# The mean of x taken off by a second TensorE matmul of the turned rows, in place of VectorE's and GpSimd's centring

**Trace summary.** How to read it: one execution, slowest core, us unless ns; L and a number is a source line. 1 busy time by engine, 2 the same in 40 slices (tenths; PEclk the granted TensorE clock), 3 DMA queues, 4 the chain that set the end, 5 groups by cost and what they waited for, 6 DMA issues and landing times.

```text
span 388.8 us, 15416 instructions
## 1 busy us (share of the span) xinstructions
PE 376.8 (97%) x7126; PEld 251.6 (65%) x7126; DVE 269.6 (69%) x276; ACT 104.1 (27%) x255; POOL 88.8 (23%) x100
## 2 busy tenths in 40 slices
PE   8989999999999999999999999999999999999991
PEld 7868766556666666666666666666666666566781
DVE  5997544665648494948557593948576584999976
ACT  2122210401250270143016102601520170025342
POOL 2300030303059311304030402213040304030432
PEclk9999999999999999999999999999999999999996
DMA  7999999999994989898898989898998999600004
GB/s 231 330 361 365 386 386 384 387 384 386 384 386 142 328 250 339 261 329 309 286 313 260 335 274 336 253 339 278 304 312 271 328 277 345 185 4 3 3 3 137
DMA packets 62582, 108.66 MB, mean 280 GB/s; under 512 B 3499, under 2 KB 16428, under 8 KB 62518
## 3 DMA queue, kind: packets, MB, share of 16 engines
q1 hardware_dynamic: 62208, 107.52, 81.8%
q10 hardware_dynamic: 310, 0.15, 0.2%
HBM read 106.35 MB, written 1.31 MB: 277 GB/s over the span
## 4 chain that ended last, share of the span: by engine, by line
PE 86%; SPq 7%; DMA 3%; DVE 2%; issue 0%; ACT 0%
PE psum L836 44%; PE psum L790 41%; SPq L354 6%; DMA ring<-in_adj_dram 3%; PE psum L854 1%; SPq L314 1%; PE psum L864 0%; DVE turned L691 0%; DVE x_all L697 0%; DVE x_all L710 0%; DVE h_sums L729 0%; SPq L301 0%; DVE y_rep L701 0%; ACT turned L509 0%; DVE y_rep L666 0%
## 5 line engine op out<-in xcount | busy, mean ns | idle before, releaser
L625 DVE STREAM_TRANSPOSE turned<-ring 128x1280 f32<-128x1280 f32 (+1 forms) x138 | 198.4, 1498 | 64.8 <-PE psum L836 64.1
L790 PE MATMUL psum<-ring,e_all 128*64 128x256 f32 (+2 forms) x1760 | 179.0, 361 | 1.0 <-DMA ring<-in_adj_dram 1.0
L790 PEld LDWEIGHTS psum<-ring,e_all 128*64 128x64 f32 x1760 | 118.9, 137 | 62.0 <-issue 11.4
L836 PE MATMUL psum<-turned,y_rep 32*64 32x320 f32 (+1 forms) x4416 | 157.9, 433 | 1.0 <-ACT y_rep L457 1.0
L836 PEld LDWEIGHTS psum<-turned,y_rep 32*64 32x64 f32 x4416 | 96.5, 132 | 57.7 <-issue 8.3
L402 POOL TENSOR_TENSOR h_sums<-h_new,h_sums 128x320 f32<-128x320 f32 (+1 forms) x72 | 61.4, 884 | 272.0 <-ACT h_new L470 272.0
L457 ACT COPY y_rep<-y_own 32x256 f32<-32x256 f32 (+2 forms) x152 | 59.5, 391 | 90.6 <-DVE y_own L635 88.8
L470 ACT COPY h_new<-psum 128x320 f32<-128x320 f32 (+1 forms) x72 | 29.3, 433 | 159.2 <-PE psum L836 139.9
L635 DVE STREAM_TRANSPOSE y_own<-psum 128x256 f32<-128x256 f32 (+2 forms) x11 | 4.6, 422 | 42.0 <-PE psum L790 42.0
L625 DVE STREAM_TRANSPOSE ring<-ring 128x1024 f32<-128x1024 f32 (+1 forms) x22 | 28.3, 1352 | 0.1
L836 PE MATMUL psum<-ring,y_rep 32*64 32x256 f32 (+1 forms) x704 | 22.5, 404 | 0.0
(11 more groups left out here) (57 smaller groups left out, 76.2 us busy)
## 6 DMA issues: line engine op xcount, KB each, us to landing
ring<-in_adj_dram SPq DMA_DIRECT2D x160, 512.0 KB, 5.4
ring<-in_adj_dram SPq DMA_DIRECT2D x10, 1024.0 KB, 14.2
ring<-in_adj_dram SPq DMA_DIRECT2D x10, 640.0 KB, 10.3
ring<-in_adj_dram SPq DMA_DIRECT2D x10, 384.0 KB, 7.2
x_all<-in_x_dram SPq DMA_DIRECT2D x5, 256.0 KB, 4.5
out_dram<-x_all SPq DMA_DIRECT2D x2, 384.0 KB, 3.3
out_dram<-x_all SPq DMA_DIRECT2D x2, 256.0 KB, 2.3
ring<-in_constants_dram ACTq DMA_DIRECT2D x1, 96.0 KB, 3.2
```

Of the source, the lines that this page charges most:

```text
L625: nc.vector.transpose(slot(b, k).rearrange("p (m t i) -> p t m i", i=Q, m=GA), of.rearrange("p t (m j) -> p t m j", j=Q)).then_inc(t_ready, 1)
L790: mm = pe.matmul(y_ps(b)[D * c:D * (c + 1), 0:cols], e_all[:, t * D:(t + 1) * D], panels(b)[:, t, cols * c:cols * (c + 1)], start=(t == 0) ...
L836: mm = pe.matmul(h_ps(b, chunk)[g][D * h:D * (h + 1), 0:cols], y_rep[b % 2][rows, m * D:(m + 1) * D], by_half[rows, i, h], start=(m == 0 a ...
```

**Starting point.**

- time, median of 3 runs: 391.07 us (390.12 to 391.13)
- the profiled execution's own time: 390.56 us
- its span in the profile: 388.8 us
- granted TensorE clock, mean: 0.992
- TensorE busy: 376.8 us (97%)
- VectorE busy: 269.6 us (69%)
- ScalarE busy: 104.1 us (27%)
- GpSimd busy: 88.8 us (23%)

**Reference program.**

```python
u = par_u[0] * par_u[1] * (diag_u[:, None] * x[:2048] @ W_u) + x[:2048]
i = par_i[0] * par_i[1] * (diag_i[:, None] * x[2048:] @ W_i) + x[2048:]
e = concatenate([u, i])
h = adj @ (adj.T @ e)
g = (h - mean(h)) * rsqrt(var(h) + 1e-5) * gamma + beta + x
out = layernorm(x + g)                     # over the 64 columns
```

**Change tried.**

`mean_x` on VectorE and the five adds on GpSimd go. A second constant matrix, `fold2`, holds the 64x64 matrix I - 1/64 twice on its diagonal, copied there by VectorE. `embed` multiplies the same turned rows by `fold2` as well, into banks 5 and 6 of PSUM, and `add_e` adds from there; `embed` waits for `e_ready` instead of `e_scaled` before it writes the banks again. In TensorE's list the third embedding moves ahead of the first load of `multiply`, and the fifth ahead of the fourth.

```diff
+        fold2 = first[:, 3396:3396 + P]
+        xc_ps = [bank[5], bank[6]]
...
         @block.gpsimd
         def _(pool):
-            for k in range(NBATCH):
-
-                pool.wait_ge(x_meant, k + 1)
-                e_k = by_panel(e_all[:, k * BATCH * D:(k + 1) * BATCH * D])
-                nc.gpsimd.tensor_tensor(e_k, by_panel(x_batch(k)), on_rows(x_sum[k % 2]), ALU.add).then_inc(x_centred, 1)
-
...
-            act.wait_ge(w_zeroed, 1)
+            act.wait_ge(w_zeroed, 2)
...
+            nc.vector.memset(fold2, 0.0).then_inc(w_zeroed, 1)
             nc.vector.memset(eps, EPS).then_inc(w_zeroed, 1)
...
-            def mean_x(k):
-
-                dve.wait_ge(x_in[k], 16)
-                if k >= 2:
-                    dve.wait_ge(x_centred, k - 1)
-                nc.vector.tensor_reduce(x_sum[k % 2], by_panel(x_batch(k)), AXIS.X, ALU.add).then_inc(x_summed, 1)
-                dve.wait_ge(x_summed, k + 1)
-                nc.vector.tensor_scalar(x_sum[k % 2], x_sum[k % 2], -1.0 / D, None, ALU.mult).then_inc(x_meant, 1)
-
-            mean_x(0)
...
+            dve.wait_ge(const_in, 16)
+            dve.wait_ge(w_zeroed, 1)
+            for h in range(2):
+                at = slice(h * D, (h + 1) * D)
+                nc.vector.tensor_copy(fold2[at, at], fold_sb[at, :]).then_inc(fold_ready, 1)
...
                 dve.wait_ge(e_scaled, k + 1)
-                dve.wait_ge(x_centred, k + 1)
-                e_k = e_all[:, k * BATCH * D:(k + 1) * BATCH * D]
-                nc.vector.tensor_tensor(e_k, e_tmp[k % 2], e_k, ALU.add).then_inc(e_ready, 1)
-
-            mean_x(1)
-            add_e(0)
-            add_e(1)
-            mean_x(2)
-            mean_x(3)
-            add_e(2)
-            mean_x(4)
-            add_e(3)
-            add_e(4)
+                nc.vector.tensor_tensor(e_all[:, k * BATCH * D:(k + 1) * BATCH * D], e_tmp[k % 2], xc_ps[k % 2][:, :],
+                                        ALU.add).then_inc(e_ready, 1)
+
+            for k in range(NBATCH):
+                add_e(k)
...
             def embed(k):
                 pe.wait_ge(xt_ready, k + 1)
                 if k >= 2:
-                    pe.wait_ge(e_scaled, k - 1)
+                    pe.wait_ge(e_ready, k - 1)
                 g = 0 if k * BATCH < NU else 1
                 for j in range(BATCH // 2):
                     at = slice(j * P, (j + 1) * P)
-                    mm = pe.matmul(xw_ps[k % 2][:, at], xt_sb[k % 2][:, at], w2[:, g * P:(g + 1) * P], start=True, stop=True)
+                    pe.matmul(xw_ps[k % 2][:, at], xt_sb[k % 2][:, at], w2[:, g * P:(g + 1) * P], start=True, stop=True)
+                    mm = pe.matmul(xc_ps[k % 2][:, at], xt_sb[k % 2][:, at], fold2, start=True, stop=True)
                 mm.then_inc(xw_ready, 1)
...
-            pe.wait_ge(w_zeroed, 1)
+            pe.wait_ge(w_zeroed, 2)
+            pe.wait_ge(fold_ready, 2)
             embed(0)
             embed(1)
             turn_x(2)
+            embed(2)
             behind(0, 0)
-            embed(2)
             turn_x(3)
             behind(0, 1)
             embed(3)
             turn_x(4)
-            behind(0, 2, 3)
+            behind(0, 2)
             embed(4)
-            behind(0, 4, 5, 6, 7, 8, 9)
+            behind(0, 3, 4, 5, 6, 7, 8, 9)
```

More of the change, by code:

```diff
@@ L81, in gnn_layer @@
         w_mean = stat[:, 4:6]
-        x_sum = [stat[:, 8:16], stat[:, 16:24]]
         c_sum = stat[:, 24:24 + NT]
@@ L163, in gnn_layer @@
         w_ready = sem("w_ready")
-        x_summed = sem("x_summed")
-        x_meant = sem("x_meant")
-        x_centred = sem("x_centred")
+        fold_ready = sem("fold_ready")
         e_scaled = sem("e_scaled")
```

**Estimate beforehand.** TensorE was taken as the bound, never short of work in the first 20 us and 86% of the chain of waits. Second product +4.8 us, less 0.35 us, gave +4.45 us on 391.07: predicted 395.3 us, range 393.0 to 396.8.

**After the run.** The edit cost 0.86% of the run time.

| | before | after |
|---|---|---|
| median of 5 runs each | 390.85 us (390.12 to 391.13) | 394.84 us (392.45 to 395.25) |
| ratio, with its 95% interval | | 1.0086 [1.0049, 1.0123] |
| the profiled execution's own time, span | 390.56, 388.8 us | 392.45, 390.6 us |
| TensorE, VectorE, GpSimd busy | 376.8, 269.6, 88.8 us | 378.7, 265.1, 83.5 us |

The change makes the kernel slower by 3.4 us by the ratio, 1.9 to 4.8 us by its interval. The times after lie in two groups, two of five near 392.6 us and three near 395.1 us; the profiled execution is of the lower group.

The account below looks back on a forecast made before the run.

Parts of the forecast that it names:

- The sum: Whole kernel: second product 4.8 us later, less 0.35 us given back by the wait for adj, +4.45 us on 391.07 us.
- sixteen more passes in the first two embeddings: First two embeddings on TensorE: sixteen new passes priced at the later, faster pace, adding 1.94 us.
- eight more in each of the three later ones: Last three embeddings on TensorE: eight new passes each, 0.97 us per eight, adding 2.91 us.
- third embedding waits for ScalarE's copy: Third embedding, now right behind its turn: TensorE waits for ScalarE's 0.59 us copy, about 0.65 us with the handover.
- a load of adj now stands behind the last embedding: Last embedding: the 0.7 us load now follows it, so VectorE is free 4.8 us later instead of 5.5.
- start of the second product: Second product, after VectorE's turn of y: starts near 30.3 us instead of 25.47 us.
- given back by TensorE's vanished wait for adj at 42.86 us: TensorE's wait for adj at 42.86 us absorbs 0.35 us of the lateness; no later wait could absorb any.
- The step that taking the sums and adds of x off VectorE and GpSimd buys little: Beside embedding: five sums, scalings and adds ran in VectorE's idle time or on GpSimd, so removal buys little; no size given.
- The rival: Embeddings: new passes overlap old ones or fill hidden gaps, second product unchanged or 1 us earlier, about 391.0 us; within 0.3%: 0.08.
- The step that missed: First two embeddings: sixteen old passes slow at 3.21 us, sixteen new ones at the later pace, 1.94 us.

**Why the prediction was right.**

**The main cause.** The change gives TensorE 40 more passes (20 matmuls of two passes) in the first 23 us, where it has hardly any idle time, and every later product waits behind them. The matmuls alone, added to the kernel before with nothing else changed, made it slower by a ratio of 1.0066 [1.0041, 1.009]. With all else of the change in place and only those matmuls left out the ratio was 0.9988 [0.9969, 1.0006]. Between that and the full change (1.0086 [1.0049, 1.0123], and 1.0105 [1.0063, 1.0147] in a second set of executions) lie 3.8 to 4.6 us; 40 passes of 0.112 us are 4.5 us. The traces of the changed kernel with and without those matmuls, both at full pace, say the same: the five embeddings took 4.4 us longer with them.

**Direction and size.** The forecast was slower, 395.3 us, and the median is 394.84 us. The sum was +4.45 us, for passes added ahead of VectorE's turns of adj, and so ahead of the second product, which needs y turned behind them (the first product is that of e and adj, the second the first with the turned block); the ratios give +3.4 and +4.1 us. In the trace of a second execution of the changed kernel, one in which TensorE's passes are slow at first as they are in the trace of the kernel before, the steps can be laid beside it:

| step | forecast | measured |
|---|---|---|
| sixteen more passes in the first two embeddings | 1.94 us | 1.53 us (4.58 in place of 3.05 us) |
| eight more in each of the three later ones | 2.91 us | 2.77 us (0.99, 0.89, 0.89) |
| third embedding waits for ScalarE's copy | 0.65 us | 0.67 us idle, 0.75 with the handover |
| a load of adj now stands behind the last embedding | -0.7 us | -0.66 us |
| later start of the first embedding | none | 0.14 us |
| start of the second product | 25.47 to 30.3 us | 30.06 us |
| given back by TensorE's vanished wait for adj at 42.86 us | 0.35 us | 0.22 us (fourth product 44.74 to 49.11 us) |
| end | +4.45 us | +4.1 us (span 388.8 to 392.9 us) |

So the path and its terms were right beside this execution. The passes were priced too high by 0.55 us in all: 0.97 us is the length of eight passes' row, and eight more cost 0.89 to 0.99 us, while in the first two embeddings full pace came about 0.4 us earlier than in the trace of the kernel before, an estimate from the lengths of their passes.

The step that taking the sums and adds of x off VectorE and GpSimd buys little held: 4.5 and 5.3 us of their work are gone. With that work and without it VectorE's first turn of adj comes 1.43 to 1.44 us after TensorE's first pass behind the last embedding. With the whole change but the second matmuls the median was 0.77 us below the kernel before, and the interval of the ratio does not exclude zero.

For the pace of the new passes the Trainium skill, page "TensorE: Matmul & The Clock Gate", section "LDWEIGHTS (loading the stationary operand)", gives the load of the stationary operand as its columns divided by 1.2, in ns; worked out for 128 columns that is an estimate of 107 ns. The trace, where each pass has its own 128-column load, agrees nearly in the distance from pass to pass at full pace, 112 ns. It does not in the rest: the rows of these loads are 191 ns long in the mean, and slow passes are 213 ns apart.

**The rival**, that the added passes would overlap with others or fill hidden gaps, with about 391.0 us: it did not come. In the first trace of the changed kernel the 32 passes of the first two embeddings follow each other at 0.112 us without a gap, and with the second matmuls left out the five embeddings took 4.4 us less, nearly the 4.5 us of all 40 passes.

**The step that missed.** The forecast put the first sixteen old passes at their slow pace and the sixteen new ones at full pace, and left the start of the first embedding where it was, as if both moments were fixed. They aren't. In one execution of the changed kernel full pace was there before 6.8 us, the second product started at 28.11 us and the time was 392.45 us; in another it came at about 9.6 us, the product started at 30.06 us, and the time was 394.73 us. Of these 1.95 us between the products, 1.01 us are the faster passes of the first two embeddings. The other 0.94 us are their earlier start, at 6.77 against 7.71 us, which took early pace and weights that landed about 1 us earlier. The change itself ties that start to the weights more closely: TensorE now waits also for `fold2`, which VectorE copies behind its work on the weights, 7.45 us in the second trace. With the second matmuls left out TensorE was idle for 0.64 us at this place, and with its old order for 0.76 us; the profile puts both down to a copy of ScalarE that this embedding does not need. The forecast had no term for this wait.

In the first case the forecast start, 30.3 us, is 2.2 us too late, and that case's time lies below the forecast range of 393.0 to 396.8 us. Two of the five first runs do, at 392.45 and 392.87 us. That the median lies inside is in part luck: seven of nine executions took 393.9 us or more, and neither the sum nor the range had a term for the others.

The slow passes take 0.213 us. With the old order of embeddings put back into the changed kernel, the granted clock in such a stretch reads 0.50, the lower of the two levels (1.2 GHz), shortly after TensorE had been idle for 0.76 us; in the slow first stretches of the other traces the column reads 1.00, and only the length of the passes tells. The Trainium skill, page "TensorE: Matmul & The Clock Gate", section "Part 1: The HAM clock gate (the "warmup" mystery)", says that the moment of the rise differs from run to run of the same kernel; the two traces of the changed kernel, full pace before 6.8 us and at about 9.6 us, agree.

**What stays open.** Only two executions of the changed kernel have a trace, so the two groups of its times, near 392.6 and near 395 us, are explained by one trace each, and how much early pace alone is worth isn't measured. I had also supposed that the kernel before hides a late rise in its idle time. Without its early matmuls of zeros it was slower by 1.0057 [1.003, 1.0083], so at best part of it is hidden. In its trace 0.57 us of lateness got past the wait for adj at 42.86 us, and a stop of 1.66 us at 49.9 us with a fallen clock behind it cost 4.07 us more; the queue that carries instructions moved nothing from 41 to 49 us there, where in the kernel before it has a packet every 6 to 7 us in this stretch, which hints at TensorE having run out of instructions and is not tested. What the untraced runs lost their time to isn't known. Whether the waits and the new order add up to 1.5 us to the cost of the passes isn't settled either: the matmuls alone cost a ratio of 1.0066, the whole change 1.0086 and 1.0105, and the intervals overlap.

**What to carry to other kernels.**

Moving small work from an engine with idle time to the one that is busy end to end costs its full length, however cheap a matmul looks: count the passes (two for each float32 matmul here), price one from a row at full pace, and look for the waits that could absorb them, by place and size, before and behind the change. Work on an engine with idle time is free as long as no one waits for it; check this by the distance from what it follows to what follows it, with the work and without. A constant that a second engine has to prepare is a new wait at the first use. Where a wait has several conditions, the profile may name one that was not needed: hold the times of all against the start. For a stage in the first 10 us, give the range a term for when TensorE comes to full pace and when the first data land, by tracing more than one execution.

**What was not expected of the hardware.**

- The moment at which TensorE's passes go from 0.213 to 0.112 us moved from before 6.8 us to about 10 us among six traces that start alike; in the two without the early matmuls of zeros it came at about 11.3 and 12 us. Between two executions of one kernel it made 1.01 us in 32 passes, of 2.3 us between their times (392.45 and 394.73 us).
- In two executions of one kernel, with the loads issued at the same time, VectorE could begin on the weights at 4.51 and at 5.58 us.
- After full pace at 5 to 6.5 us, an idle stretch of 0.76 us was followed, 0.7 us later, by about 3 us at a granted clock of 0.50. Idle stretches of 0.64 and 0.67 us in another trace were not.
- A stop of 1.66 us in the middle of a product, which no semaphore explains, was followed by the same fall; 80 passes took 10.52 in place of 8.85 us.
